# The product W1 W2^T placed between the value tiles, W1 and more of x turned by DMA

### What is the reference?

```python
xn = _layernorm(x)
x = x + attn(xn) + ffn(xn)

def attn(x):                       # D = 1024, 4096 rows per sequence
    Q = x @ W1 + b1
    K = x @ W2 + b2
    V = x @ W3 + b3
    scores = einsum('bse,bte->bst', Q, K) / sqrt(1024)
    return einsum('bst,bte->bse', softmax(scores), V) @ W4 + b4

def ffn(x):                        # W_real, W_imag: 512 x 512, unfolded from G1, G2
    xr, xi = split(x, 2)
    return concat([xr @ W_real.T - xi @ W_imag.T + bias_real,
                   xr @ W_imag.T + xi @ W_real.T + bias_imag])
```

### Which lines change?

The row blocks of A move from the stretch after step 15 into steps 13 to 20, one in each, ahead of that step's value tile and in two ring banks of their own. The products with b1 come after step 9, the one with b2 after step 20. TensorE turns x tiles 0 to 7 and W2 alone: tiles 8 to 31 and all eight row blocks of W1 are turned by DMA. W2T moves to the last quarter of XT, so tile 24's transpose waits for the last product of A. W1 is loaded behind normalizations 4 to 7 instead of 4, 6, 7 and 9, and VectorE's weight operations (n = 7 to 20) are spread over steps 10 to 16.

```diff
-AFOLD = 16
-NPE = 12
+AFOLD = 13
+NPE = 8
...
-    W2T = V[:, 16:24, :]
+    W2T = XT[:, :, 3072:4096]
...
     def step_groups(k):
         w2 = [("w2", k - 1)] if 1 <= k < 9 else []
-        w1 = [("w1", k - 9)] if 9 <= k < 13 else []
-        return ([("xn", k + 2)] if k + 2 < NPE else []) + w2 + w1
+        return ([("xn", k + 2)] if k + 2 < NPE else []) + w2
...
             if k >= NPE:
+                if k == 24:
+                    e.wait_ge(s_am, 16)
                 e.dma_start_transpose(XT[:, :, rows(k)], xnn[k % 2]).then_inc(d_xt[k % 2], 16)
...
-            if k in (13, 14):
-
-                if k == 13:
+            if k in (11, 13, 15, 17):
+
+                p = (k - 11) // 2
+                if p == 0:
                     e.wait_ge(s_w2tp, 8)
-                e.wait_ge(d_w1[k - 11], 16)
-                for m in (2 * k - 22, 2 * k - 21):
+                e.wait_ge(d_w1[p], 16)
+                for m in (2 * p, 2 * p + 1):
                     e.dma_start_transpose(W1T[:, :, rows(m)], W1raw[:, m, :]
-                                          ).then_inc(d_w1t, 16)
+                                          ).then_inc(d_w1t[p], 16)
...
-            elif k in (4, 6, 7, 9):
+            elif k in (4, 5, 6, 7):
...
     # vector_program
+            if k == 10:
+                e.wait_ge(s_cm, 1)
+                e.tensor_copy(cc[:, :], bank[2][:, 0:9]).then_inc(s_c, 1)
+            if 10 <= k < 17:
+                weight_op(2 * k - 13)
+                weight_op(2 * k - 12)
+            elif 17 <= k < 24:
+                weight_op(k + 4)
...
     # scalar_program, step(k)
+            if AFOLD <= k < AFOLD + 8:
+                for n in (2 * (k - AFOLD), 2 * (k - AFOLD) + 1):
+                    e.wait_ge(s_am, n + 1)
+                    e.activation(A[:, k - AFOLD, 512 * (n % 2):512 * (n % 2 + 1)],
+                                 bank[2 + n % 2], AF.Identity).then_inc(s_ae, 1)
...
     # tensor_program
+        def a_block(m):
+            e.wait_ge(d_w1t[m // 2], 32)
+            for h in range(2):
+                if m >= 1:
+                    e.wait_ge(s_ae, 2 * m + h - 1)
+                elif h == 0:
+                    e.wait_ge(s_c, 1)
+                for j in range(8):
+                    mm = e.matmul(bank[2 + h], W1T[:, j, rows(m)],
+                                  W2T[:, j, h * 512:(h + 1) * 512],
+                                  start=(j == 0), stop=(j == 7))
+                mm.then_inc(s_am, 1)
...
+        for k in range(NT - 1):
+            for g in step_groups(k):
                 turn(g)
+            if AFOLD <= k < AFOLD + 8:
+                a_block(k - AFOLD)
...
             v_half(k, 0)
             v_half(k, 1)
+            if k == 9:
+                small_c()
+            elif k == AFOLD + 7:
+                u_row()
```

More of the change, by code:

```diff
@@ L146, in build_nc @@
     s_gtp, s_w3tp, s_w34m = sem("gtp"), sem("w3tp"), sem("w34m")
-    s_xtp, s_vmm, s_w2tp, s_w1tp = sem("xtp"), sem("vmm"), sem("w2tp"), sem("w1tp")
+    s_xtp, s_vmm, s_w2tp = sem("xtp"), sem("vmm"), sem("w2tp")
     s_cm, s_am, s_ubm = sem("cm"), sem("am"), sem("ubm")
@@ L171, in build_nc @@
     d_g2, d_bb, d_bc = sem("d_g2"), sem("d_bb"), sem("d_bc")
-    d_w1t = sem("d_w1t")
+    d_w1t = [sem(f"d_w1t{k}") for k in range(4)]
     d_w2 = [sem(f"d_w2{k}") for k in range(4)]
@@ L186, in step_groups @@
         w2 = [("w2", k - 1)] if 1 <= k < 9 else []
-        w1 = [("w1", k - 9)] if 9 <= k < 13 else []
-        return ([("xn", k + 2)] if k + 2 < NPE else []) + w2 + w1
+        return ([("xn", k + 2)] if k + 2 < NPE else []) + w2
     groups = ([("w3", m) for m in range(8)] + [("xn", 0), ("xn", 1)]
-              + [g for k in range(AFOLD) for g in step_groups(k)])
+              + [g for k in range(NT) for g in step_groups(k)])
     seq = {g: q for q, g in enumerate(groups)}
@@ L216, in sync_program @@
                 e.dma_start(xg[k % 4], x_d[rows(k + 4), :]).then_inc(d_xg[k % 4], 16)
-            if k in (13, 14):
-                if k == 13:
+            if k in (11, 13, 15, 17):
+                p = (k - 11) // 2
+                if p == 0:
                     e.wait_ge(s_w2tp, 8)
-                e.wait_ge(d_w1[k - 11], 16)
-                for m in (2 * k - 22, 2 * k - 21):
+                e.wait_ge(d_w1[p], 16)
+                for m in (2 * p, 2 * p + 1):
                     e.dma_start_transpose(W1T[:, :, rows(m)], W1raw[:, m, :]
-                                          ).then_inc(d_w1t, 16)
-            if k == 18:
+                                          ).then_inc(d_w1t[p], 16)
+            if k == 22:
                 e.dma_start(b4_in, bass.AP(b4_d.tensor, 0, [[0, 128], [1, 1024]])
@@ L305, in gpsimd_program @@
                 load_pair(W2raw, w2_d, k + 1, d_w2[k + 1])
-            elif k in (4, 6, 7, 9):
+            elif k in (4, 5, 6, 7):
                 if k == 4:
                     e.wait_ge(s_gtp, 4)
-                n = (4, 6, 7, 9).index(k)
+                n = k - 4
                 load_pair(W1raw, w1_d, n, d_w1[n])
@@ L351, in evict_group @@
                 return
-            e.wait_ge({"w3": s_w3tp, "xn": s_xtp, "w2": s_w2tp, "w1": s_w1tp}[kind], n + 1)
-            dst = {"w3": W3T, "xn": XT, "w2": W2T, "w1": W1T}[kind]
+            e.wait_ge({"w3": s_w3tp, "xn": s_xtp, "w2": s_w2tp}[kind], n + 1)
+            dst = {"w3": W3T, "xn": XT, "w2": W2T}[kind]
             e.tensor_copy(dst[:, :, rows(n)], pt[0]).then_inc(s_pt[0], 1)
@@ L358, in step @@
                 shift(k + 3)
-            if k < AFOLD:
-                for g in step_groups(k):
-                    evict_group(g)
+            for g in step_groups(k):
+                evict_group(g)
             if k + 4 < NT:
@@ L384, in weight_op @@
                                 ).then_inc(s_wdv, 1)
-        def weight_ops(n0, n1):
-            for n in range(n0, n1):
-                weight_op(n)
         e.wait_ge(s_id, 2)
@@ L406, in vector_program @@
         e.wait_ge(s_g1x, 2)
-        weight_ops(0, 7)
+        for n in range(7):
+            weight_op(n)
         evict_group(("w3", 4))
@@ L417, in vector_program @@
         stats(3)
-        for k in range(AFOLD):
+        for k in range(NT):
             step(k)
[L420 to L433, removed]
+            if k == 10:
[6 more added lines that the diff above has]
+                weight_op(k + 4)
+            if k == AFOLD + 8:
+                for h in range(2):
+                    e.wait_ge(s_ubm, 2)
+                    e.tensor_copy(ub[:, 512 * h:512 * (h + 1)], bank[2 + h]).then_inc(s_ub, 1)
+                e.wait_ge(s_ub, 2)
+                e.reduce_sum(su[:, :], ub[:, :], axis=AX.X).then_inc(s_su, 1)
+            if k == 24:
                 e.wait_ge(d_bb, 16)
@@ L538, in step @@
         def step(k):
-            if k >= 1 and k != AFOLD:
+            if k >= 1:
                 evict_v(k - 1)
-            if k < AFOLD:
-                for g in step_groups(k):
-                    evict_group(g)
+            for g in step_groups(k):
+                evict_group(g)
+            if AFOLD <= k < AFOLD + 8:
[3 more added lines that the diff above has]
+                                 bank[2 + n % 2], AF.Identity).then_inc(s_ae, 1)
             if k + 4 < NT:
@@ L637, in turn @@
                 d_w, raw, done = {"w3": (d_w3[n], W3raw, s_w3tp),
-                                  "w2": (d_w2[n // 2], W2raw, s_w2tp),
-                                  "w1": (d_w1[n // 2], W1raw, s_w1tp)}[kind]
+                                  "w2": (d_w2[n // 2], W2raw, s_w2tp)}[kind]
                 e.wait_ge(d_w, 16)
@@ L652, in v_half @@
                     e.wait_ge(s_w34e, 18)
-                elif k in (AFOLD, AFOLD + 1):
-                    e.wait_ge(s_ae, k - AFOLD + 7)
                 else:
@@ L670, in g_group @@
                 elif c == 0:
-                    e.wait_ge(s_ae, 8)
+                    e.wait_ge(s_ae, 16)
                     for k in (0, 1):
@@ L736, in tensor_program @@
         fold34(17, 18)
-        for k in range(AFOLD):
-            gs = step_groups(k)
-            for g in gs:
-                turn(g)
[L742 to L775, removed]
@@ L777, in tensor_program, with small_c @@
-        for k in range(AFOLD, NT - 1):
+        def small_c():
+            for b in range(2):
+                e.wait_ge(s_pt[b], (len(groups) - 1 - b) // 2 + 1)
+            for m in range(8):
+                for j in range(8):
+                    e.matmul(bank[2][:, m:m + 1], W2T[:, j, rows(m)], b1c[:, j:j + 1],
+                             start=(j == 0), stop=(j == 7))
+            for j in range(8):
+                mm = e.matmul(bank[2][:, 8:9], b2rep[:, j, :], b1c[:, j:j + 1],
+                              start=(j == 0), stop=(j == 7))
+            mm.then_inc(s_cm, 1)
@@ new lines, in u_row @@
+        def u_row():
+            for h in range(2):
+                e.wait_ge(s_ae, 15 + h)
+                for j in range(8):
```

(9 more changed lines are left out.)

### Where does the old version spend its time?

One profiled execution on the slowest core, in us unless ns is written; L12 is line 12 of the kernel. 1 busy time (PEld: TensorE's weight loads), 2 busy tenths in 40 slices (PEclk: granted clock), 3 DMA queues, 4 the chain that ended last, 5 costly groups with the idle time before them and its releaser, 6 DMA issues.

```text
span 1290.9 us, 16352 instructions; the slowest of 8 cores (1287.7 to 1290.9 us)
## 1 busy us (share of the span) xinstructions
PE 1268.6 (98%) x6022; PEld 589.2 (46%) x6142; DVE 523.0 (41%) x860; ACT 329.5 (26%) x463; POOL 170.7 (13%) x123
## 2 busy tenths in 40 slices
PE   6999999999999999999999999999999999999998
PEld 4555444444444444444444444444444444444443
DVE  3455671543144414442444343443444244414442
ACT  2453243222211132212122321122212212221111
POOL 2232133211011101111111111111111011101110
PEclk9999999999999999999999999999999999999999
DMA  9889192122222223221222222220233022322222
GB/s 134 195 196 221 39 215 50 34 66 71 60 66 66 66 49 80 68 66 33 66 77 71 49 63 68 66 66 33 72 79 78 34 66 66 66 66 66 66 66 66
DMA packets 178846, 100.74 MB, mean 78 GB/s; under 512 B 160824, under 2 KB 162896, under 8 KB 178768
## 3 DMA queue, kind: packets, MB, share of 16 engines
q1 hardware_dynamic: 173152, 91.28, 29.1%
q0 software_dynamic: 5408, 8.39, 4.4%
q10 hardware_dynamic: 208, 0.02, 0.0%
HBM read 51.43 MB, written 16.78 MB: 53 GB/s over the span
## 4 chain that ended last, share of the span: by engine, by line
PE 98%; DMA 1%; issue 1%; POOL 0%; ACT 0%; DVE 0%; POOLq 0%; ACTq 0%; DVEq 0%
PE ring L795 34%; PE po L837 33%; PE ring L676 9%; PE po L658 4%; PE pf L658 4%; PE pf L822 2%; PE pf L815 2%; PE pf L808 2%; PE po L713 1%; PE ring L645 1%; DMA V<-W 1%; PE po L764 1%; PE pf L764 1%; PE pf L713 1%; PE po L868 1%
## 5 line engine op out<-in xcount | busy, mean ns | idle before, releaser
L795 PE MATMUL ring<-XT,GT 128*128 128x512 bf16 x2004 | 444.9, 379 | 2.5 <-ACT Et L617 0.2
L837 PE MATMUL po<-V,ET 128*128 128x512 bf16 x1945 | 436.1, 379 | 2.1
L795 PEld LDWEIGHTS ring<-XT,GT 128*128 128x128 bf16 x2048 | 200.3, 98 | 242.0 <-issue 0.6
L837 PEld LDWEIGHTS po<-V,ET 128*128 128x128 bf16 x1984 | 194.1, 98 | 234.1
L481 DVE TENSOR_REDUCE mx<-ring 128x1 f32<-128x512 f32 x256 | 176.8, 691 | 222.5 <-PE ring L795 222.4
L507 DVE SCALAR_TENSOR_TENSOR xr<-po,rrv,xr 128x1024 f32<-128x1024 f32 x31 | 39.8, 1284 | 419.7 <-PE po L837 419.7
L329 POOL TENSOR_TENSOR xr<-xr,cb 128x1024 f32<-128x1024 f32 x32 | 75.1, 2346 | 941.9 <-DVE junk L486 941.9
L612 ACT ACTIVATE S<-ring 128x512 f32<-128x512 f32 x128 | 76.4, 597 | 423.7 <-DVE mx L481 423.6
L617 ACT ACTIVATE Et<-ring,ngm 128x2048 bf16<-128x2048 f32 x32 | 63.0, 1967 | 300.6 <-DVE ngm L500 300.6
L676 PE MATMUL ring<-XT,A 128*128 128x512 bf16 x502 | 111.1, 379 | 0.5
L676 PEld LDWEIGHTS ring<-XT,A 128*128 128x128 bf16 x512 | 50.1, 98 | 60.4
(11 more groups left out here) (104 smaller groups left out, 643.0 us busy)
## 6 DMA issues: line engine op xcount, KB each, us to landing
xr<-x SPq DMA_DIRECT2D x40, 512.0 KB, 3.4
out<-xr SPq DMA_DIRECT2D x31, 512.0 KB, 2.7
S<-x SPq DMA_DIRECT2D x16, 512.0 KB, 4.7
Et<-x SPq DMA_DIRECT2D x8, 512.0 KB, 5.1
V<-W POOLq DMA_DIRECT2D x2, 1024.0 KB, 17.3
V<-W POOLq DMA_DIRECT2D x8, 256.0 KB, 18.8
V<-W POOLq DMA_DIRECT2D x4, 512.0 KB, 21.3
A<-W POOLq DMA_DIRECT2D x4, 512.0 KB, 8.4
```

What stands on the lines that cost most here:

```text
L795: mm = e.matmul(bank[tb % 4], GT[:, c, rows(i % 4)], XT[:, c, tb * 512:(tb + 1) * 512], start=(c == 0), stop=(c == 7))
L837: mm = e.matmul(po[:, v * 512:(v + 1) * 512], ET[:, i % 2, tj, :], V[:, tj, v * 512:(v + 1) * 512], start=(tj == 16), stop=(tj == 15))
```

### How long did it take before?

| | before |
|---|---|
| median of 3 runs | 1292.47 us (1292.4 to 1293.03) |
| profiled execution | 1292.45 us |
| its span, slowest core (2) | 1290.9 us (cores: 1287.7 to 1290.9 us) |
| TensorE busy | 1268.6 us, 98% of the span |
| VectorE, ScalarE, GpSimd busy | 523.0, 329.5, 170.7 us |
| granted TensorE clock, core 2 | 1.00 |
| chain that ended last | PE 98%, DMA 1%, issue 1% |
| TensorE idle in 0 to 250 us, by releaser | DMA V<-W 4.3, DVE 4.2, DMA A<-b 3.2, ACT ET 0.6, ACT Et 0.2, issue 0.2 us |

### Did it help?

The edit hardly moved the run time (-0.35%).

The changed kernel takes 1288.02 us (median of 7 executions, 1287.65 to 1288.77); the kernel before took 1293.0 us in the same comparison (median of 7). The ratio is 0.9965, with a 95% interval from 0.9955 to 0.9974: between 3.4 and 5.8 us less.

What follows compares the result with a forecast made beforehand. The prediction took TensorE, busy for 98% of the span, to bound the kernel. Eight turns removed and no new wait gave 1292.5 - 3.5 = 1289.0 us, range 1288.0 to 1291.2 us.

Steps and rivals of the forecast that it cites:

- Eight turns at 0.44 us, 3.5 us in all: TensorE's queue: removing the turns of x tiles 8 to 11 and W1 row blocks 0 to 3 saves 3.5 us.
- The sum, 1289.0 us, range 1288.0 to 1291.2: Whole kernel: 1292.5 us less 3.5 us of removed turns gives 1289.0 us; faster by over 0.2% had chance 0.78.
- Before, TensorE's rows follow one another with a single wait of 0.6 us: Kernel before, start of value tiles to 200 us: TensorE waits only once, 0.6 us, so work taken from its queue counts.
- its measure of what holds: Tile 15 before the change, in tile 12's new queue place: normalization 17 released at 117.52, value tile at 118.00, no wait.
- Tile 12 is the tight one and should just hold: Step 12: transpose behind two W1 transposes (3.6 us), issued near 97 us, landing 100 to 104, step starting near 106.
- The products of A, b1 and b2 cost the same elsewhere, and the longer steps give DMA time: Moved products: same matmuls, 3.45 us a row block; steps 13 to 20 twice as long, giving DMA and evictions time.
- The way to the other side: late transposes, 1294.9 us: DMA queues hold tiles 9 to 12 back by about 5.9 us, ending at 1294.9 us; slower by over 0.2%: 0.07.

### Why was the prediction right?

**Eight turns at 0.44 us, 3.5 us in all.** Right, and this is the main cause of the measured outcome. (A turn is the transposition of one x tile or W1 row block on TensorE, eight 128x128 matmuls.) From the first value tile to the first product with A the kernel before needs 145.86 us on a core that doesn't wait, and the changed kernel 142.28 us on all eight cores; 3.58 us is eight times 0.447. With all eight turns given back to TensorE and A left beside the value tiles, the stretch is 145.86 us again and the kernel as slow as before (ratio 0.9997, 0.9987 to 1.0007). With the four turns of x given back it is 144.07 us, half way (ratio 0.9981, 0.9971 to 0.9992).

**The sum, 1289.0 us, range 1288.0 to 1291.2.** Measured 1288.02 us, at the low edge. The ratio to the kernel before, 0.9965 (0.9955 to 0.9974), means 4.5 us less, with 3.58 us inside the interval. What the other 0.9 us is isn't settled, and it may be no more than scatter: in that comparison the kernel before took 1292.7 us (median of the six executions behind the ratio), but in the 23 behind the ratios of the experiments it took 1291.58 us, which is 3.56 us above the changed kernel. So that 1288.02 us fell just inside the range is partly luck; the term of 3.5 us was right by itself. Two other candidates are known: in the six kernels profiled the first value tile begins between 53.2 and 56.8 us from core to core, and the slowest core of the profiled executions started 0.45 us earlier after than before; and the wait for x tile 15, told next, which the prediction didn't have.

**Before, TensorE's rows follow one another with a single wait of 0.6 us.** That was the reading of one core, the slowest, and 0.22 us of that wait is a matmul whose record is missing there. On four of the other seven (1, 5, 6 and 7) TensorE waited 0.5 to 1.0 us for x tile 15, whose transpose stood behind the W1 blocks. The prediction used tile 15, which on the slowest core landed just in time, as its measure of what holds, and on half of the cores it didn't quite hold. The change removed the wait. But with the W1 transposes of the kernel before issued two steps earlier, and nothing else changed, the wait went too and the time didn't move measurably (ratio 0.9998, 0.9988 to 1.0008).

**Tile 12 is the tight one and should just hold.** Right. Its transpose was to be issued near 97 us and to land by 100 to 104 us, with its value tile near 106 us. On the slowest core it was issued at 97.71, had landed by 102.97, and the value tile began at 105.42: 2.45 us of room. The two W1 blocks ahead of it took 4.37 us of issue, not 3.6.

**The products of A, b1 and b2 cost the same elsewhere, and the longer steps give DMA time.** Right. A block of A still takes 3.45 us beside a value tile, the products with b1 take 1.80 us and the one with b2 3.45 us in either place, and TensorE waits at none of them.

**The way to the other side: late transposes, 1294.9 us.** It didn't happen for tiles 9 to 12, which were meant. Its price, 5.9 us, was an idle time of GpSimd, and such a time need not reach TensorE: in the changed kernel GpSimd idled 6.13 us for tile 12's transpose, and TensorE waited for nothing there. But late transposes are a real danger. With the eight turns taken away and A left in one stretch, TensorE waited 1.4 to 2.0 us for tile 14 on every core and for others besides, and the kernel was slower than before (ratio 1.0012, 1.0002 to 1.0022), though TensorE had the same 3.58 us less to do. So the new place of A, worth nothing alone, goes with letting the turns go: from step 13 to step 20 a step lasts 6.9 us in place of 3.45, and the W1 blocks are needed one after another in place of all at once. That no order of the transposes would come in time with A in one stretch is not shown; one order was measured.

The Trainium skill, on the page "VectorE: DVE Perf Modes", section "Rules for kernel authors", would transpose 128x128 on TensorE wherever a result in PSUM will do, and by DMA otherwise. The turned x and W1 go to XT and W1T, into which VectorE and ScalarE had to copy what TensorE turned, so here the rule names DMA, and this case's runs agree: each group of eight such transposes cost 0.447 us on TensorE, the bound, and nothing in the DMA queues, as long as it landed in time.

### What carries over to other kernels?

When one engine is busy for 98% of the span, a change is worth the work that it takes off that engine's queue, and the trace gives it to a few hundredths of a microsecond: count start to start, not durations (a turn shows 0.61 us and costs 0.45 us). Work handed to DMA is free only up to the time of its first use, so look for the one transfer with the least room between landing and use, and spread the engine's own work so that this room grows; a new order that gains nothing alone may go with a gain that the old order measured here didn't give. Read the waits on all cores: the slowest core of one execution may lack the wait that half of the others have.

### What did the runs show of the hardware that wasn't expected?

A wait can cost about twice its length, though not on every core. In the kernel with the turns gone and A in one stretch, core 3 waited 2.0 us for tile 14; the granted TensorE clock then read 0.61 and 0.53 in the next two stretches of 2 us, near the lower of its two levels (1.2 of 2.4 GHz), and the value tile took 5.30 us in place of 3.62. Core 2 lost the same 1.7 us after a wait of 1.96 us. On core 6 a wait of 1.71 us, after one of 1.50 us a value tile earlier, left the clock at 1.00. On core 7 it fell to 0.57 behind two shorter waits, of 1.60 and 0.59 us, two value tiles apart, and the small products with b1 that follow the second; on core 0 waits of 1.61 and 0.64 us in the same two places, and the same small products, left it at 1.00. What decides between them these runs don't show. The Trainium skill, on the page "TensorE: Matmul & The Clock Gate", Part 1, says that the array's clock runs at 1.2 GHz by default and that activity releases it to 2.4 GHz; the two levels in these rows agree.

DMA ran full without TensorE noticing. Between 75 and 125 us SyncE's DMA queue took 93 to 104% of the sixteen engines' time on the eight cores, in place of 75 to 82% before, and issuing a pair of W1 blocks held SyncE for 3.5 to 6.1 us in place of 3.4 to 4.9. The median time from issue to landing of an x transpose, 3.1 to 5.1 us before from core to core, became 4.3 to 5.2 us.
